# A cross-attention projection moved into the channel mix that precedes it, with a new layout of its rows

## The diff under test

The stage that projected the queries is gone. Its work (normalising the rows, transposes, the product, three parts, the stores) stands inside the channel mix, for the group before the one whose hidden units are computed; the stores and parts are finished another step later. Each chunk of the channel mix's hidden units is now followed by the output product of the chunk two earlier, and the squares lie in a ring of four. The channel mix's weights are loaded and split during the time mix, on GpSimd. The columns of the query and key weights are reordered so that the dimension is outermost in q_parts and k_parts; a sequence's rows then come in 7 loads instead of 13, each dimension's 16 heads in one run, the query rows broadcast. Only two sequences are loaded before attention begins, instead of four; the others, the values and the 8-bit weights are loaded and prepared inside it. Attention has three score banks in place of two, the transposed maxima share a bank with the output product, the three rows of maxima go in one transfer, and the residual is added one sequence earlier.

The diff, cut to its core:

```diff
                     sp.dma_start(dram["values"][:, seqs, :], values[:, seqs, :]).then_inc(s["stored"], 16)
                     for part, ready in enumerate(("k1", "k2", "k3")):
                         sp.wait_ge(s[ready], done)
-                        sp.dma_start(dram["k_parts"][part].rearrange("(c p) s -> p c s", p=P)[:, :, some],
-                                     k_parts[:, part, :, some]).then_inc(s["stored"], 16)
+                        for c in range(CC):
+                            sp.dma_start(dram["k_parts"][part, seqs, c * P:(c + 1) * P, :].rearrange("b p s -> p b s"),
+                                         k_parts[:, part, c, some].rearrange("p (b s) -> p b s", s=S2)).then_inc(s["stored"], 16)
...
+            def _(sp):
+                for n, (source, at, raw) in enumerate(pieces):
+                    if n >= 2:
+                        sp.wait_ge(s["w_lo"], n - 1)
+                    sp.dma_start(raw, dram[source].rearrange("(k p) n -> p k n", p=P)[:, at, :]).then_inc(s[f"w_in{n % 2}"], 16)
+                sp.dma_start(c_wr[:], dram["fWr"].rearrange("(k p) n -> p k n", p=P)).then_inc(s["wr_in"], 16)
+                sp.wait_ge(s["wr_in"], 16)
+
...
+                for n, (source, at, raw) in enumerate(pieces):
+                    parts = c_wk if source == "fWk" else c_wv
+                    pool.wait_ge(s[f"w_in{n % 2}"], 16 * (n // 2 + 1))
+                    pool.tensor_copy(parts[0][:, at, :], raw).then_inc(s["w_hi"], 1)
+                    pool.wait_ge(s["w_hi"], n + 1)
+                    pool.tensor_tensor(parts[1][:, at, :], raw, parts[0][:, at, :].bitcast(F32), ALU.subtract).then_inc(s["w_lo"], 1)
 
...
                     dve.tensor_tensor(num[:], ratio[:], sequences(ps_v), ALU.mult).then_inc(s["rv"], 1)
                     wait(dve, s["gate"], g)
...
+def load_rows(sp, dram, q_pack, k_pack, b, came):
+
+    first = 0
+    for part in range(PARTS):
+        copies = PARTS - part
+        rows = slice(first * HD, (first + copies) * HD)
+        sp.dma_start(q_pack[rows, :, :], dram["q_parts"][part, b].rearrange("(d o h) t -> d o (h t)", o=1, d=HD)
+                     .to_broadcast([HD, copies, H * T])).then_inc(came, 16)
+        sp.dma_start(k_pack[rows, :, :], dram["k_parts"][0:copies, b].rearrange("r (d h) s -> d r (h s)", d=HD)).then_inc(came, 16)
+        first += copies
+    sp.dma_start(k_pack[MASK_ROW:MASK_ROW + 1, :, :], dram["mask_add"][bass.ds(b, 1), :]
+                 .rearrange("b (o s) -> b o s", o=1).to_broadcast([1, H, S2])).then_inc(came, 16)
...
+                sp.dma_start(w_q[:], dram["Wq"].rearrange("(k p) n -> p k n", p=P)).then_inc(s["wq_in"], 16)
+                for g in range(G):
+                    for part, q_done in enumerate(("q1", "q2", "q3")):
+                        wait(sp, s[q_done], g, CC, CC - 1)
+                        for c in range(CC):
+                            sp.dma_start(dram["q_parts"][part, g * GB:(g + 1) * GB, c * P:(c + 1) * P, :].rearrange("b p t -> p b t"),
+                                         q_parts[g % 2][:, part, c, :].rearrange("p (b t) -> p b t", b=GB)).then_inc(s[f"out{g % 2}"], 16)
+                    if 1 <= g <= READY:
+                        b = g - 1
+                        sp.wait_ge(s["out0"], 16 * PARTS * CC)
+                        sp.wait_ge(s["ones"], 2 + 2 * READY)
+                        load_rows(sp, dram, q_first[b], k_first[b], b, s["rows_in"])
+                sp.wait_ge(s["wq_in"], 16)
+                sp.wait_ge(s["rows_in"], READY * LOADED)
...
+                def gate(g):
                     for half in range(2):
-
                         wait(act, s["r"], g, 2, half)
+                        wait(act, s["gated"], g, 2, half, back=1)
                         wait(act, s["x"], g, 2, half, back=1)
                         act.activation(gated[:, half, :], ps_r[half][:], ACT.Tanh, scale=0.5).then_inc(s["th"], 1)
+
+                def relu(g, k):
+                    wait(act, s["hid"], g, HC, k)
+                    wait(act, s["lo"], g * HC + k, back=RING)
+                    act.activation(square[:, k % RING, :], ps_h[k % 2][:], ACT.Relu).then_inc(s["relu"], 1)
+
+                def high(g, k):
+                    wait(act, s["square"], g, HC, k)
+                    wait(act, s["used"], g * HC + k, back=RING)
+                    act.activation(squares[0][:, k % RING, :], square[:, k % RING, :], ACT.Copy).then_inc(s["hi"], 1)
+
+                def query_high(g):
+                    wait_stored(act, g)
+                    for c in range(CC):
+                        wait(act, s["q"], g, CC, c)
+                        act.activation(q_parts[g % 2][:, 0, c], ps_t[c][:], ACT.Copy).then_inc(s["q1"], 1)
+
+                def query_middle(g):
+                    for c in range(CC):
+                        wait(act, s["q_rest"], g, CC, c)
+                        act.activation(q_parts[g % 2][:, 1, c], q_rest[:, c], ACT.Copy).then_inc(s["q2"], 1)
+
+                def query_normalise(g):
+                    act.wait_ge(chain.linked, start + NORM_LINKS + GROUP_LINKS * (1 + g))
+                    for j in range(GT):
+                        n = g * GT + j
+                        if j == 0:
+                            wait(act, s["turned"], g, CC, CC - 1, back=1)
+                        act.activation(yhat[:, j:j + 1, :], xs[:, n:n + 1, :], ACT.Identity, bias=q_shift[:, n:n + 1],
+                                       scale=q_rstd[:, n:n + 1]).then_inc(s["yhat"], 1)
+
+                def first_chunk(g):
+                    wait(act, s["turned"], g, CC, 0)
+                    wait(act, s["q"], g, CC, CC - 1, back=1)
+                    act.activation(y_t[:, 0, :], ps_t[0][:], ACT.Copy).then_inc(s["y_t0"], 1)
+
+                def step(g):
+                    if within(g - 2):
+                        query_high(g - 2)
+                    for k in range(HC + 1):
+                        if within(g):
+                            if k == 4:
+                                gate(g)
+                            if k < HC:
+                                relu(g, k)
+                            if k > 0:
+                                high(g, k - 1)
+                        if k == 1 and within(g + 1):
+                            affine(g + 1)
+                        if k == 2 and within(g - 2):
+                            query_middle(g - 2)
+                        if k == 5 and within(g - 1):
+                            query_normalise(g - 1)
+                        if k == 6 and within(g + 2):
+                            normalise(g + 2)
                     if within(g + 1):
-                        affine(g + 1)
                         mixed_parts(g + 1)
-                    if within(g + 2):
-                        normalise(g + 2)
+                    if within(g - 1):
+                        first_chunk(g - 1)
 
                 normalise(0)
                 affine(0)
                 mixed_parts(0)
                 normalise(1)
-                groups(act, step, 2)
+                for g in range(G + 2):
+                    step(g)
 
...
+                def mixed_rest(g):
                     for c in range(CC):
                         wait(dve, s["k_hi"], g, CC, c)
                         wait(dve, s["mixed"], g, 2 * CC, 2 * c)
                         dve.tensor_tensor(k_parts[1][:, c, :], xk[:, c, :], k_parts[0][:, c, :].bitcast(F32),
                                           ALU.subtract).then_inc(s["k_lo"], 1)
 
+                def gates(g):
+                    for half in range(2):
+                        if half == 0:
+                            wait(dve, s["out"], g)
+                        else:
+                            wait(dve, s["used"], g, HC, HC - 1)
+                        wait(dve, s["th"], g, 2, half)
+                        dve.scalar_tensor_tensor(gated[:, half, :], gated[:, half, :], 1.0, ps_o[half][:].rearrange("p o c -> p (o c)"),
+                                                 ALU.add, ALU.mult).then_inc(s["gated"], 1)
+
                 def finish(g):
-                    for half in range(2):
-                        wait(dve, s["out"], g, 2, half)
-                        wait(dve, s["th"], g, 2, half)
-                        dve.scalar_tensor_tensor(gated[:, half, :], gated[:, half, :], 1.0, ps_o[half][:],
-                                                 ALU.add, ALU.mult).then_inc(s["gated"], 1)
                     for half in range(2):
                         wait(dve, s["gated"], g, 2, half)
                         wait(dve, s["sum"], g, 2, half)
                         dve.scalar_tensor_tensor(two(xs, g, half), halves(gated[:, half, :]), 0.5, two(xs, g, half),
                                                  ALU.mult, ALU.add).then_inc(s["x"], 1)
                     for j in range(GT):
-                        one = bass.ds(g * GT + j, 1)
+                        n = g * GT + j
```

(229 more changed lines are left out.)

504 lines of the change are left out of this document (192 added, 312 removed).

## The program it belongs to

```python
# x: [16, 256, 256], context: [16, 120, 256]; 16 heads of dimension 16
x = x + rwkv_block(layernorm(x))      # time mix (wkv scan), then channel mix:
    #   kk = square(relu(xk @ fWk.T));  x + sigmoid(xr @ fWr.T) * (kk @ fWv.T)
x = x + cross_attention(context, layernorm(x), mask)
    #   q = tgt @ Wq.T, k = src @ Wk.T, v = src @ Wv.T
    #   softmax(where(mask, q.k / 4, -inf)) @ v, then @ Wo.T
x = x + ffn(layernorm(x))             # weights rounded to 8 bits, activations to 16 bits,
    #   gelu(x_sim @ W_in_sim + b_in), rounded, @ W_out_sim + b_out
```

## The kernel as it stood

| | |
|---|---|
| time, median of 3 (lowest to highest) | 975.72 us (973.95 to 976.16) |
| the profiled execution's time | 976.13 us |
| its span | 974.3 us |
| granted TensorE clock, mean | 0.916 |
| TensorE busy | 787.0 us (81%) |
| VectorE busy | 694.0 us (71%) |
| ScalarE busy | 551.3 us (57%) |
| GpSimd busy | 128.5 us (13%) |
| DMA queue 1 | 79635 packets, 49.19 MB, 32.3% of 16 engines' span |

### Its profile

One profiled execution on the slowest core, in us unless ns is written; L12 is line 12 of the kernel. 1 busy time (PEld: TensorE's weight loads), 2 busy tenths in 40 slices (PEclk: granted clock), 3 DMA queues, 4 the chain that ended last, 5 costly groups with the idle time before them and its releaser, 6 DMA issues. The chain is left out here.

```text
span 974.3 us, 14880 instructions
## 1 busy us (share of the span) xinstructions
PE 787.0 (81%) x5200; PEld 600.7 (62%) x5200; DVE 694.0 (71%) x1112; ACT 551.3 (57%) x867; POOL 128.5 (13%) x100
## 2 busy tenths in 40 slices
PE   4745999999739999999995673499988984985898
PEld 3634888888528778888884331266666642442897
DVE  1372899989686768676754872677888846995797
ACT  1445999986545555445543452155555553775994
POOL 1000000000022201222205950000000002330000
PEclk9976999999869999999997787599999996997899
DMA  9520000000020000000005399859999500000012
GB/s 249 171 72 31 0 1 1 1 1 1 0 97 2 1 0 0 0 0 0 0 1 145 99 139 167 139 52 109 118 118 107 46 2 6 1 0 1 22 65 87
DMA packets 79689, 49.89 MB, mean 51 GB/s; under 512 B 30379, under 2 KB 79019, under 8 KB 79275
## 3 DMA queue, kind: packets, MB, share of 16 engines
q1 hardware_dynamic: 79635, 49.19, 32.3%
HBM read 33.37 MB, written 15.40 MB: 50 GB/s over the span
## 5 line engine op out<-in xcount | busy, mean ns | idle before, releaser
L865 PE MATMUL c_ps_h<-c_xk,c_wk 128*128 128x512 f32 x384 | 97.7, 404 | 19.0 <-DVE c_xk L804 9.6
L1255 DVE TENSOR_REDUCE a_top<-a_ps_s 128x4 f32<-128x480 f32 x128 | 78.5, 651 | 28.4 <-PE a_ps_s L1337 27.0
L865 PEld LDWEIGHTS c_ps_h<-c_xk,c_wk 128*128 128x128 f32 x384 | 69.8, 191 | 44.6 <-DVE c_square L830 20.5
L1236 ACT ACTIVATE a_probs<-a_ps_p 120x512 f32<-120x512 f32 x128 | 70.1, 590 | 42.7 <-PE a_ps_p L1351 42.5
L873 PE MATMUL c_ps_o<-c_wv,c_squares 128*128 128x256 f32 x768 | 94.2, 284 | 0.0
L873 PEld LDWEIGHTS c_ps_o<-c_wv,c_squares 128*128 128x128 f32 x768 | 92.7, 192 | 0.1
L1337 PE MATMUL a_ps_s<-k_pack,q_pack 97*128 97x120 bf16 x512 | 52.7, 232 | 33.0 <-PEq L953 19.2
L1683 PE MATMUL o_ps<-w_out,o_hi 128*128 128x256 f32 x256 | 62.9, 287 | 16.3 <-DVE o_lo L1651 16.2
L757 ACT ACTIVATE c_square<-c_ps_h 128x512 f32<-128x512 f32 x64 | 38.3, 598 | 60.9 <-PE c_ps_h L865 58.1
L1337 PEld LDWEIGHTS a_ps_s<-k_pack,q_pack 97*128 97x128 bf16 x512 | 35.9, 104 | 55.7 <-issue 30.5
L1683 PE MATMUL o_ps<-w_out,o_lo 128*128 128x256 f32 x256 | 61.8, 283 | 0.0
(11 more groups left out here) (261 smaller groups left out, 1806.9 us busy)
## 6 DMA issues: line engine op xcount, KB each, us to landing
q_pack<-q_parts SPq DMA_DIRECT2D x96, 128.0 KB, 6.4
q_parts<-p_q_parts SPq DMA_DIRECT2D x24, 256.0 KB, 6.8
k_pack<-k_parts SPq DMA_DIRECT2D x96, 60.0 KB, 6.6
xs<-in_x SPq DMA_DIRECT2D x4, 1024.0 KB, 12.9
out<-xs SPq DMA_DIRECT2D x16, 256.0 KB, 2.2
k_parts<-s_k_parts SPq DMA_DIRECT2D x6, 480.0 KB, 7.3
s_ctx<-in_ctx SPq DMA_DIRECT2D x2, 960.0 KB, 9.9
context_values<-s_values SPq DMA_DIRECT2D x2, 960.0 KB, 6.2
```

Of the source, the lines that this page charges most:

```text
L865: last = pe.matmul(ps_h[h % 2][:], w_k[w_part][:, k, h * P:(h + 1) * P], k_parts[x_part][:, k, :], start=(n == 0 and k == 0), stop=(n == l ...
L1236: act.activation(probs[:, p, :], ps_p[p % 2][0:S2, :], ACT.Exp, scale=HD ** -0.5).then_inc(s["probs"], 1)
L1255: dve.tensor_reduce(top[:, tile, quad * 4:quad * 4 + 4], ps_s[n % 2][:, 0:4 * S2].rearrange("p (h s) -> p h s", h=4), AX.X, ALU.max, negat ...
```

## Forecast, written ahead of the run

TensorE was taken to set the channel mix's pace, at least 33.5 us per group after the change. Terms of -25, -5, -8, +6, +4 and +3 summed to -25, so 951 us; the prediction was 948 us, range 920 to 972.

## Timing with the edit

Run time went up by 2.7%.

The changed kernel took 1001.66 us (median of 4, 998.33 to 1008.3) against 975.94 us before, measured beside it: a ratio of 1.0268, 95% interval 1.0201 to 1.0336. The profiled execution spans 996.5 us, 22.2 more than before.

A forecast was written before the change was run, and what follows sets the result against it.

The forecast's parts named there:

- third bank -8: Attention: the third score bank takes part of the 27.0 us in which the maxima wait for scores, about -8 us.
- quantisation +6: Attention: the quantisation of weights moves into this stage, adding 6 us.
- two sequences ready +4: Start of attention: only two sequences are ready there, adding 4 us.
- 35 us per group: Channel mix with the projection merged in: 35 us per group against 29.0 before, 8 x 6 = 48 us added.
- a tail of 27 us after the last group: Between channel mix and attention: a serial tail of about 27 us instead of 100.1, 73 us removed.
- a gain of 25: Channel mix and projection together: 48 us added in the groups against 73 removed after them, net -25 us.
- about 5 more from the weights: Start of the channel mix: weight splitting leaves it, about -5 us.
- 48 less 5 for the weights: Channel mix: 8 x 6 = 48 us added by longer groups, about 5 us saved as weight splitting leaves its start.
- The 40 us group that I feared: Channel mix: VectorE's order could make each group 40 us, 88 added against 73 removed; slower overall given 0.09.
- the 1000 us named for that case: Whole kernel: about 1000 us with 40 us groups, all small costs kept and no gain from the third bank.
- The early stages at +3: First two stages: stores of keys in 240-byte rows may delay the first, GpSimd's splitting the second, together +3 us.

## Afterwards

### Why the prediction was right and wrong

The kernel became 2.7% slower because attention grew by 57.8 us while the merged projection gained 34.3. The prediction's terms for attention came to +2 (third bank -8, quantisation +6, two sequences ready +4). The main cause of the growth, 32.5 of the 57.8 us, is the order of work on engines that take it in program order and in SyncE's queue of transfers: GpSimd's quantisation stood ahead of a 0.4 us expansion (the copy that spreads a sequence's values into the block that TensorE multiplies by), the residual stood behind the last maxima of a step, and row loads stood behind rows of maxima that were not yet there. With these three orders turned round (two score banks and the maxima's own bank among them, as before), and all the work left in attention, attention took 206.8 us instead of 239.3 and the kernel 963.95 us instead of 1001.66, below the 974.8 us of the kernel before. The Trainium skill, "PSUM — Partial Sum Buffer", section "Engine vs sequencer instructions", says that the queues of ScalarE, VectorE and GpSimd "are strict FIFO"; the trace agrees, with the expansion at 676.05 us right behind the 7.10 us of rounding.

- *The channel mix: right.* I forecast 35 us per group and a tail of 27 us after the last group, a gain of 25 and about 5 more from the weights. Measured were 34.35 per group, a tail of 27.66, and 34.3 gained up to the first score. The channel mix, from its first transposes to its last output product, grew by 33.9 us where the terms came to 43 (48 less 5 for the weights): the group time was right, but the first group took 29.7. VectorE's program order did cost something: TensorE waits 2.38 us per group for the first low part, behind the finish. The 40 us group that I feared did not come; that the time ended near the 1000 us named for that case is chance.
- *The quantisation at 6 us: the step that failed most.* It cost 26.8, in two steps of 24.7 and 24.9 us among steady ones of 11.36 (a step is the time from one sequence's output product to the next). I counted work that moves, and did not ask what stands behind it on GpSimd, which had been nearly idle in attention (4.43 of 117.10 us). TensorE waited 8.2 us for the expansion, after 3.0 for VectorE's scales, and then ran at the lower clock (16 products in 1.93 us instead of 1.07). Placing the quantisation one sequence later, with the same work, brought 987.02 us and took away 11.8 of the 26.8. The other 15.0, 7.5 each, are by estimate 3.0 of VectorE's scales, 3.1 of the lower clock and 1.6 of a VectorE cast that lasted until GpSimd's rounding ended.
- *The third score bank at -8 us: wrong in sign.* A steady step went from 10.58 to 11.36, 8.0 us over the eleven steps that follow the first two stretches. The bank itself helps: with two banks, and the rest of the new order, a step took 13.55. But it came with a residual moved behind the last maxima, into the one stretch in which VectorE frees no score bank, and an output product moved ahead of the last scores; with two banks these two places together cost 2.97 us a step. I credited the bank with part of the 27 us in which the maxima waited for scores, and gave the moved residual no cost. With the old order and two banks the steps were 10.58 again and the kernel took 986.96 us.
- *Only two sequences ready at +4 us: under-sized.* The first two stretches of attention grew by 18.3. The loads of the third and fourth sequence were issued only after the rows of maxima ahead of them in the queue, and TensorE waited 15.2 us for rows, 12.5 of them for these two sequences'. With the loads issued ahead the kernel took 991.26 us; 11.1 of the 18.3 us remained, 7.2 of it as a wait for a row of maxima.
- *The end of attention: missing from the sum.* The last three steps grew by 4.6 us; with the old steady order they grew by 0.9 (23.87 us against 22.94), so this too is mostly order and not the turning of the weights that now stands there.
- *The early stages at +3: in line, but not resolved.* The first transposes of the time mix came at 82.86 us instead of 79.11, and those of the channel mix at 278.64 instead of 274.45. In the six other kernels profiled with the same early code the latter came between 275.85 and 281.59, and no run tells the keys' stores from GpSimd's splitting.

So the range failed mainly on one assumption: that work moved beside a stage that TensorE and VectorE share costs a part of its duration. Where it stands in the program decided 32.5 of the 57.8 us. With the three orders turned round 25.3 us of growth stay, 15.2 of them at the start of attention and 9.7 in the two quantising steps. What is not settled is the price of each part of the start that remains: the fills of ones on GpSimd, the loads and the values share the first 40 us, and no run took them apart, though with the loads put ahead two of them were issued within 0.02 us of the end of the fill that they need.

### What to carry to other kernels

When work moves into a stage, write down for each engine which later instruction of that engine the critical engine needs next, and put the moved work behind it; a 0.4 us copy behind 10.7 us of GpSimd's work made TensorE wait 8.2 us, and moving the work behind the copy gave back 5.9 us a time. An added buffer and a moved consumer are two changes: here the buffer saved 2.2 us a step net beside the moved consumer, and with two buffers the moved consumer and output product cost 3.0. Put large transfers that need nothing ahead of a small one that must wait for an engine, and then look at what the small one waits for.

### What the runs showed of the hardware that was not expected

What a transfer took from its issue to its landing went with what had been issued shortly before, and hardly with its size. In the changed kernel the third row of maxima, 24 KB, was issued at 619.83 us, and the first logits of that sequence, which wait for it, start at 635.32, 15.5 us later; with the row loads ahead they start 14.9 us later (611.75 and 626.60). The 1440 KB of values and 1024 KB of weights had been issued at most 8.1 us before. Of the transfers issued in 619.83 to 635.32 us, the one of 3.8 KB took 15.0 us to land and the one of 384 KB 14.8; in 728 to 796 us the same two took 5.5 and 5.4 (medians). No run tells the order of the queue from the sharing of the DMA engines. A high DMA share need not cost anything. The windows of the kernel before, in steady attention:

```profile
660.30:777.40 117.10, 105.72 (x1345) 72.99 (x1344) 97.48 (x221) 63.80 (x134) 4.43 (x11) 1.00 1.13 101
```

and of the changed kernel:

```profile
728.00:796.20 68.20, 60.89 (x735) 39.70 (x734) 53.01 (x121) 35.62 (x73) 2.40 (x6) 1.00 0.40 72
```

The row loads kept the DMA share at 1.13, and TensorE waited for no row load in that stretch; the new layout brought it to 0.40, and with the old order of attention the step was 10.58 us as before.

GpSimd's operations hold up some of VectorE's. VectorE's timeline in the changed kernel:

```profile
590.40 0.18 DVE L1330 CAST top_parts<-a_top 128x32 bf16<-128x32 f32 x1
...
590.96 1.71 DVE L1334 CAST top_parts<-a_top_rest 128x32 bf16<-128x32 f32 x1
592.70 0.19 DVE L1336 TENSOR_TENSOR top_parts<-a_top_rest,top_parts 128x32 bf16<-128x32 f32 x1
...
598.42 3.12 DVE L1330 CAST top_parts<-a_top 128x32 bf16<-128x32 f32 x1
601.58 0.43 DVE L1332 TENSOR_TENSOR a_top_rest<-a_top,top_parts 128x32 f32<-128x32 f32 x1
```

and GpSimd's:

```profile
590.93 1.69 POOL L1243 MEMSET k_pack<- 4x1920 bf16 x1
...
598.00 3.51 POOL L1245 MEMSET q_pack<- 1x4096 bf16 x1
601.57 0.40 POOL L1263 COPY v_block<-values 120x256 f32<-120x256 f32 x1
```

The cast of 0.18 us takes 1.71 and 3.12 us when it starts during a fill, and ends with it (592.67 and 601.54 against 592.62 and 601.51), though the two touch different tiles. The reductions beside the same fills keep their usual length. So does a subtraction of two tiles: 0.19 us at 592.70, beside a fill of 592.68 to 596.19; beside GpSimd's copy at 601.57, which reads a tile, it takes 0.43 and ends at 602.01 against 601.97. The Trainium skill, "SBUF — State Buffer", section "SBUF: two separate sides", says that VectorE and GpSimd share a port pair by an exclusive lock that the first to start keeps for its whole instruction; on VectorE's side it names operations in a two-port mode and, only against a GpSimd operation that reads SBUF, those with two inputs in SBUF. These rows agree; that the cast runs in such a mode, no row shows.
